# Gathers two steps ahead and merged query operations in the embedding, one normalisation for both halves in attention, and a second engine for low halves in the shared expert

**Trace summary.** How to read it: one execution, slowest core, us unless ns; L and a number is a source line. 1 busy time by engine, 2 the same in 40 slices (tenths; PEclk the granted TensorE clock), 3 DMA queues, 4 the chain that set the end, 5 groups by cost and what they waited for, 6 DMA issues and landing times. The chain is left out here.

```text
span 2746.7 us, 70845 instructions
## 1 busy us (share of the span) xinstructions
PE 2475.9 (90%) x28184; PEld 1979.4 (72%) x28184; DVE 1960.5 (71%) x4430; ACT 1536.8 (56%) x2107; POOL 1384.8 (50%) x1621
## 2 busy tenths in 40 slices
PE   5988688988988867999975999999999999999997
PEld 3555356666666647888853888888888888888886
DVE  6888699999999844878855656666666666666653
ACT  5777499899899923333322444444444444444443
POOL 6777236776776770000002555555556555555553
PEclk9999699999999978999986999999999999999998
DMA  4666566766676527223224443343434333434232
GB/s 139 199 199 194 129 141 163 157 164 161 158 165 160 131 75 232 73 78 93 74 59 124 77 80 54 71 78 79 79 78 83 75 72 54 82 75 82 43 50 24
DMA packets 245226, 295.65 MB, mean 108 GB/s; under 512 B 45344, under 2 KB 217760, under 8 KB 244896
## 3 DMA queue, kind: packets, MB, share of 16 engines
q1 hardware_dynamic: 189600, 221.87, 30.3%
q0 software_dynamic: 55296, 69.25, 14.9%
HBM read 185.61 MB, written 105.38 MB: 106 GB/s over the span
## 5 line engine op out<-in xcount | busy, mean ns | idle before, releaser
L971 PE MATMUL experts_gu_ps<-experts_chunks,experts_wgu 128*128 128x256 f16 x6144 | 704.5, 273 | 2.5 <-DVE experts_h L1023 1.5
L971 PEld LDWEIGHTS experts_gu_ps<-experts_chunks,experts_wgu 128*128 128x128 f16 x6144 | 599.8, 98 | 72.9 <-DVE experts_h L1023 1.8
L1600 POOL DMA_INDIRECT out<-experts_y,experts_ids x256 | 425.3, 1661 | 436.4 <-DVE experts_y L1700 377.9
L1009 ACT ACTIVATE experts_silu<-experts_gu_ps 128x512 f32<-128x512 f32 x384 | 208.6, 595 | 629.3 <-PE experts_gu_ps L976 629.3
L1023 DVE SCALAR_TENSOR_TENSOR experts_h<-experts_gu_ps,experts_silu 128x512 f32<-128x512 f32 x384 | 251.0, 686 | 423.6 <-PE experts_gu_ps L976 336.8
L992 PE MATMUL experts_y_ps<-experts_wd,experts_h_hi 128*128 128x192 f16 x3072 | 396.3, 246 | 0.8 <-DVE experts_h_lo L1029 0.8
L813 DVE TENSOR_SCALAR att_dist<-att_d_ps 128x512 f32<-128x512 f32 x576 | 375.9, 678 | 25.9 <-PE att_d_ps L706 15.3
L992 PE MATMUL experts_y_ps<-experts_wd,experts_h_lo 128*128 128x192 f16 x1536 | 377.9, 246 | 0.0
L1587 POOL DMA_INDIRECT experts_rows<-packs,experts_ids x256 | 272.2, 1063 | 153.4 <-issue 59.2
L1029 DVE TENSOR_TENSOR experts_h_lo<-experts_h,experts_h_hi 128x512 f16<-128x512 f32 x384 | 250.6, 688 | 47.9 <-ACT experts_h_hi L1016 40.8
L992 PEld LDWEIGHTS experts_y_ps<-experts_wd,experts_h_hi 128*128 128x128 f16 x3072 | 270.5, 98 | 13.3 <-issue 10.6
(11 more groups left out here) (212 smaller groups left out, 4741.8 us busy)
## 6 DMA issues: line engine op xcount, KB each, us to landing
att_moving<-stack SPq DMA_DIRECT2D x128, 192.0 KB
att_fixed<-stack SPq DMA_DIRECT2D x256, 96.0 KB
packs<-att_xpack SPq DMA_DIRECT2D x64, 224.0 KB, 3.1
gates_pack<-packs SPq DMA_DIRECT2D x32, 448.0 KB, 5.1
values<-emb_vals SPq DMA_DIRECT2D x64, 204.0 KB
att_vals<-values SPq DMA_DIRECT2D x64, 204.0 KB
h<-emb_h SPq DMA_DIRECT2D x64, 192.0 KB
att_hb<-h SPq DMA_DIRECT2D x64, 192.0 KB, 2.6
```

The lines of the kernel that those rows point to most:

```text
L971: pe.matmul(self.gu_ps[v][:, half, j, :], w[v][j][:, s, cols], chunks[v][:, x, tokens], start=j == 0 and c == 0, stop=False, skip_group_ch ...
L1009: self.nc.scalar.activation(self.silu[:, u % 2], self.gu_ps[u % 2][:, :, 0, :], ACT.Silu, scale=1.0 / SPLIT).then_inc(self.silu_done, 1)
L1600: nc.gpsimd.indirect_dma_start(out=out_dram, in_=y[:, a, s, :], in_offset=None, compute_op=ALU.add, out_offset=bass.IndirectOffsetOnAxis(a ...
```

**Old kernel.**

| stretch of the profiled execution, us | PE busy, us | DVE | ACT | POOL | PEclk |
|---|---|---|---|---|---|
| embedding, 130 to 200 | 62.20 | 58.07 | 54.13 | 55.02 | 1.00 |
| attention, 550 to 690 | 124.83 | 134.83 | 128.49 | 99.85 | 1.00 |
| shared expert, 1100 to 1200 | 97.27 | 81.45 | 36.04 | 0.00 | 1.00 |
| whole span, 2746.7 | 2475.9 | 1960.5 | 1536.8 | 1384.8 | 0.966 |

**Task.**

```python
w = round(clip(weight / ws, -127, 127))
h = take(w, x) * ws                              # embedding: 16384 rows of 192
n = layernorm(h)
Q, V = heads(n @ Wqk.T), heads(n @ Wv.T)
d2 = |Q_n|^2 + |Q_m|^2 - 2 Q_n . Q_m
attn = softmax(-sqrt(max(d2, 0)) / 4)
h = h + (attn @ V) @ W_out.T + b_out
x = layernorm(h)
scores = sigmoid(x @ gate_weight.T)              # 16 experts, each takes its 2048 best tokens
y[ids] += score * ((silu(x[ids] @ Wg.T) * (x[ids] @ Wu.T)) @ Wd.T)
out = h + y + (silu(x @ Ws_g.T) * (x @ Ws_u.T)) @ Ws_d.T
```

**Patch.** In the embedding the gathers are issued two steps ahead into three row buffers and read the ids in place, without a copy; the split of the normalised rows and all that follows it stands one step later. The queries lie as two halves of 96 rows rather than 128 and 64, so that square, copy, rest and store are one operation each; the square sums use a 96-column selector for both halves. In attention both halves of a sequence are transposed, then normalised by one reciprocal and one product; the transposed chunks lie in spare columns of two other PSUM tensors and are copied in two operations. In the shared expert GpSimd makes the low halves of odd units.

```diff
-        picked = m.sb("picked", [P, 2, STEPS], U32)
-        picked_done = m.sem("picked_done")
-        row = m.sb("row", [P, 2, STEPS, D], F32)
+        HALF = D // 2
+        ROWS_AHEAD = 3
+        row = m.sb("row", [P, ROWS_AHEAD, STEPS, D], F32)
...
+        xn = m.sb("xn", [P, 3, STEPS, D], F32)
         pack = m.sb("pack", [P, 2, STEPS, PACK], F16)
...
+        picks = m.sb("picks", [HALF, HD // 2, HEADS], F32)
+        q_parts = m.sb("q_parts", [HALF, 2, 2, 2, SEQ], F16)
+        q_sq = m.sb("q_sq", [HALF, 2, SEQ], F32)
         s_parts = m.sb("s_parts", [HEADS, 2, 2, SEQ], F16)
         vals = m.sb("vals", [P, 2, STEPS, VROW], F32)
         chunk_bank = m.bank("chunk_ps", F16)
         chunk_ps = chunk_bank[:].rearrange("p (c n) -> p c n", n=SEQ)
...
             def step(i):
-                t = i.back(-1)
-                if t.live(NB):
-                    a = t.slot(2)
-                    need(pool, scaled, t.times(1, -1))
-                    nc.gpsimd.tensor_copy(picked[:, a, :], ids_of(t)).then_inc(picked_done, 1)
-                    need(pool, picked_done, t.times(1, 1))
+                t = i.back(1 - ROWS_AHEAD)
+                if t.live(NB):
+                    a = t.slot(ROWS_AHEAD)
+                    need(pool, scaled, t.times(1, 1 - ROWS_AHEAD))
                     for s in range(STEPS):
+                        at = STEPS * t.c + s
                         nc.gpsimd.indirect_dma_start(
                             out=row[:, a, s, :], out_offset=None, in_=emb,
-                            in_offset=bass.IndirectOffsetOnAxis(ap=picked[:, a, s:s + 1], axis=0)).then_inc(got[a], 16)
-                t = i.back(1)
-                if t.live(NB):
-                    a = t.slot(2)
+                            in_offset=bass.IndirectOffsetOnAxis(ap=k["ids"][:, at:at + 1], axis=0)).then_inc(got[a], 16)
+                t = i.back(2)
+                if t.live(NB):
+                    a, x = t.slot(2), t.slot(3)
                     pool.wait_ge(hi_done, t.times(1, 1))
-                    nc.gpsimd.tensor_tensor(pack[:, a, :, D:2 * P], xn[:, a, :, P:D], pack[:, a, :, P:D], ALU.subtract)
-                    nc.gpsimd.tensor_tensor(pack[:, a, :, 2 * P:PACK], xn[:, a, :, 0:P], pack[:, a, :, 0:P],
+                    nc.gpsimd.tensor_tensor(pack[:, a, :, D:2 * P], xn[:, x, :, P:D], pack[:, a, :, P:D], ALU.subtract)
+                    nc.gpsimd.tensor_tensor(pack[:, a, :, 2 * P:PACK], xn[:, x, :, 0:P], pack[:, a, :, 0:P],
                                             ALU.subtract).then_inc(lo_done, 1)
 
-            def ids_of(t):
-                return k["ids"][:, STEPS * t.c:STEPS * t.c + STEPS]
-
-            run_steps(NB, 1, 1, step)
+            run_steps(NB, ROWS_AHEAD - 1, 2, step)
 
         @block.vector
         def _(dve):
             for a in range(2):
                 nc.vector.memset(vals[:, a], 1.0)
             nc.vector.memset(chunk_bank[:].bitcast(F32), 0.0).then_inc(set_up, 1)
+            dve.wait_ge(quarters, 2)
+            nc.vector.tensor_reduce(head_picks[:], wide_picks[:], AX.X, ALU.add).then_inc(quarters, 1)
...
-            def query_rest(t, half):
-                if t.live(NB):
-                    a, rows = t.slot(2), (P, REST)[half]
-                    if half == 0:
-                        dve.wait_ge(qhi_done, t.times(1, 1))
-                        need(dve, stack_out[a], t.use(2, 16 * WRITES))
-                    nc.vector.scalar_tensor_tensor(
-                        out=q_parts[0:rows, a, 1, half, :], in0=q_ps[a][0:rows, half, :], scalar=inv,
-                        in1=q_parts[0:rows, a, 0, half, :], op0=ALU.mult, op1=ALU.subtract).then_inc(qlo_done, 1)
+            def query_rest(t):
+                if t.live(NB):
+                    a = t.slot(2)
+                    dve.wait_ge(qhi_done, t.times(1, 1))
+                    need(dve, stack_out[a], t.use(2, 16))
+                    nc.vector.scalar_tensor_tensor(out=q_parts[:, a, 1], in0=q_ps[a][0:HALF], scalar=inv, in1=q_parts[:, a, 0],
+                                                   op0=ALU.mult, op1=ALU.subtract).then_inc(qlo_done, 1)
...
                 rounded_rows(i)
                 normalised_rows(i.back(1))
                 quantised_rows(i)
+                query_rest(i.back(5))
                 statistics(i)
-                query_rest(i.back(4), 0)
+                square_rest(i.back(6))
                 moments(i)
-                query_rest(i.back(4), 1)
-                square_rest(i.back(5))
-
-            run_steps(NB, 0, 5, step)
+
+            run_steps(NB, 0, 6, step)
...
-                    nc.scalar.activation(q_sq[:, 0, :], q_ps[a][:, 0, :], ACT.Square, scale=inv)
-                    nc.scalar.activation(q_sq[0:REST, 1, :], q_ps[a][0:REST, 1, :], ACT.Square,
-                                         scale=inv).then_inc(qsq_done, 1)
-                    need(act, stack_out[a], t.use(2, 16 * WRITES))
-                    for half, n in ((0, P), (1, REST)):
-                        last = nc.scalar.activation(q_parts[0:n, a, 0, half, :], q_ps[a][0:n, half, :], ACT.Copy, scale=inv)
-                    last.then_inc(qhi_done, 1)
+                    nc.scalar.activation(q_sq[:], q_ps[a][0:HALF], ACT.Square, scale=inv).then_inc(qsq_done, 1)
+                    need(act, stack_out[a], t.use(2, 16))
+                    nc.scalar.activation(q_parts[:, a, 0], q_ps[a][0:HALF], ACT.Copy, scale=inv).then_inc(qhi_done, 1)
...
-                keep_queries(i.back(4))
-                keep_values(i.back(4))
-                split(i.back(1))
-                keep_chunks(i.back(2))
-                keep_squares(i.back(5))
-
-            run_steps(NB, 0, 5, step)
+                split(i.back(2))
+                keep_queries(i.back(5))
+                keep_chunks(i.back(3))
+                keep_values(i.back(5))
+                keep_squares(i.back(6))
+
+            run_steps(NB, 0, 6, step)
...
-                t = i.back(2)
+                t = i.back(3)
...
-                t = i.back(4)
+                t = i.back(5)
                 if t.live(NB):
                     a = t.slot(2)
                     pe.wait_ge(qsq_done, t.times(1, 1))
                     need(pe, slo_done, t.times(1, -1))
-                    pe.matmul(s_ps[a], picks[:, 0, :], q_sq[:, 0, :], start=True, stop=False)
-                    pe.matmul(s_ps[a], picks[0:REST, 1, :], q_sq[0:REST, 1, :], start=False, stop=True).then_inc(s_mm, 1)
-
-            run_steps(NB, 0, 5, step)
+                    every = picks[:].rearrange("p d h -> p (d h)")
+                    pe.matmul(s_ps[a], every, q_sq[:, 0, :], start=True, stop=False)
+                    pe.matmul(s_ps[a], every, q_sq[:, 1, :], start=False, stop=True).then_inc(s_mm, 1)
...
-                t = i.back(4)
+                t = i.back(5)
...
-                    sp.wait_ge(qlo_done, t.times(2, 2))
-                    rows = stack_dram[seq_of(t)][0:2 * HD, :].rearrange("(c d) (h n) -> (d h) c n", c=2, h=HEADS)
-                    for half, n in ((0, P), (1, REST)):
-                        sp.dma_start(rows[half * P:half * P + n], q_parts[0:n, a, :, half, :]).then_inc(stack_out[a], 16)
-                t = i.back(5)
+                    sp.wait_ge(qlo_done, t.times(1, 1))
+                    rows = stack_dram[seq_of(t)][0:2 * HD, :].rearrange("(c f d) (h n) -> (d h) c f n", c=2, f=2, h=HEADS)
+                    sp.dma_start(rows, q_parts[:, a]).then_inc(stack_out[a], 16)
+                t = i.back(6)
...
-        x_ps = m.bank("x_ps")
-        c_ps = m.bank("c_ps", F16)[:].rearrange("p (c n) -> p c n", n=SEQ)
+        x_ps = m.ps("x_ps", [P, STEPS, 512], F32)
+        c_ps = [o_ps[:, 3, 0:P].bitcast(F16), o_ps[:, 3, P:SEQ].bitcast(F16), x_ps[:, 0, W:512].bitcast(F16)]
...
 
-            def turn_out(r, s):
+            def turn_out(r):
                 if r.live(NB):
-                    if s == 0:
-                        pe.wait_ge(o_done, r.times(1, 1))
-                        need(pe, h1_done, r.times(1, 0))
-                    else:
-                        pe.wait_ge(att_done, r.times(2, 1))
-                    for g in range(3):
-                        last = pe.transpose(x_ps[:, g * P:(g + 1) * P], o_sb[:, g, s * P:(s + 1) * P], k["eye32"][:])
+                    pe.wait_ge(o_done, r.times(1, 1))
+                    need(pe, h1_done, r.times(1, 0))
+                    for s in range(STEPS):
+                        for g in range(3):
...
 
             def turn_pack(r):
                 if r.live(NB):
                     pe.wait_ge(lo_done, r.times(1, 1))
-                    need(pe, chunks_done, r.times(1, 0))
+                    need(pe, chunks_done, r.times(2, 0))
+                    need(pe, o_done, min(r.c + 2, NB))
                     for s in range(STEPS):
                         for c in range(3):
-                            last = pe.transpose(c_ps[:, c, s * P:(s + 1) * P], pack[:, s, c * P:(c + 1) * P], k["eye16"][:])
```

(108 more changed lines are left out.)

9 lines of the change are left out of this document (4 added, 5 removed).

**After the run.** Run time went down by 1.4%.

The kernel takes 2707.55 us (median of 4 runs, 2705.08 to 2708.49) against 2746.22 us before (4 runs, 2741.65 to 2747.75), a ratio of 0.9856 with a 95% interval of 0.9841 to 0.9870: 38.7 us less. The profiled execution of after has a span of 2703.4 us.

What follows compares the result with a forecast made beforehand. Bounds taken: embedding GpSimd, then TensorE; attention VectorE; shared expert TensorE. Savings of 19, 9 and 1 us gave 2747 - 19 - 9 - 1 = 2718 us, range 2698 to 2742 us.

Steps and rivals of the forecast that it cites:

- Embedding, forecast 19 us: Embedding: a block would fall from 4.1 to 3.8 us, 64 x 0.3 = 19 us saved.
- GpSimd's side held it: Embedding before the change: GpSimd paces it, at 4.1 us a block.
- the copy of the ids and its wait were the price: Embedding: taking the ids' copy (0.21 us) and wait (0.27 us) from GpSimd frees about 0.5 us a block there.
- TensorE then sets the pace: Embedding after the change: with GpSimd relieved, TensorE limits the block, expected at 3.8 us.
- TensorE's floor of 3.7 us: Embedding: TensorE's own time a block without its wait for GpSimd's pack, (100 - 9.8) / 24.5 = 3.7 us.
- 0.1 us was added for the wider weights of the square sums: Embedding, TensorE: square sums keep their columns but load wider float32 weights, perhaps 0.1 us more.
- VectorE was said to lose instructions: Embedding: ScalarE and VectorE lose instructions too; no size was given.
- Attention, forecast 9 us: Attention, paced by VectorE (busy 96%): net 0.15 us a block, 64 x 0.15, about 9 us saved.
- The merge, priced at 0.35 us a block: Attention, VectorE: two reciprocals of 0.224 us and two products of 0.357 us become one each, saving about 0.35 us.
- The split chunk copy: Attention, VectorE: splitting the 0.545 us chunk copy in two gives back about 0.1 us of the saving.
- the stall behind six transposes: Attention: the clamp before the normalisation waits behind six transposes rather than three, costing another 0.05 to 0.1 us.
- The rival, wider weights and a stall in attention ending at 2766 us: Weights eat the embedding's gain; VectorE stalls 0.5 us a block in attention, 19 us net slower; chance of slower 0.07.

**Why the prediction's time was right and its pacing engine wrong.**

The time, 2707.55 us, lies within the 2698 to 2742 us that were given, 10 us below the likeliest case of 2718 us. The kernel became 38.7 us faster for two reasons. The embedding, 25.6 us shorter in the traces, needed both of its halves: earlier gathers to end the waits for GpSimd and for rows, and merged query operations, because without them both VectorE and TensorE were nearly full (69.38 and 68.25 of 70 us). Attention, 16.0 us shorter, was VectorE's: of the 16.8 us that attention's part by itself saved there, 15.0 us came back when only the merged normalisation was undone.

**Embedding, forecast 19 us, measured 25.6 us.** That GpSimd's side held it was right: with the query operations merged alone the kernel took 2750.66 us beside 2746.54 us, a block stayed at 4.09 us, and TensorE's wait for GpSimd's pack grew from 9.4 to 20.8 us in 100 us. That the copy of the ids and its wait were the price was only part of it: without them alone the kernel took 2741.81 us, 4.7 us less, and VectorE still waited 7.6 us in 100 us for its rows. That wait was gone once the gathers were issued two steps ahead.

**"TensorE then sets the pace" at 3.8 us a block: this step failed.** With the whole change VectorE sets it: it is busy 68.97 of 70 us, TensorE 65.83, and a block takes 3.60 us early and 3.82 us later. The product that makes h takes 0.43 us in the early stretch and 0.82 us in the later one, where it meets a subtraction of GpSimd. With that subtraction left out it took 0.41 us (median), a block 3.59 us and the kernel 2701.1 us, although TensorE's work was the same.

Two terms behind the step were wrong. TensorE's floor of 3.7 us was its time with unmerged queries, and 0.1 us was added for the wider weights of the square sums. But merging the query operations takes work from TensorE: alone, at an unchanged 4.09 us a block, it lowered TensorE's busy time from 62.20 to 55.72 of 70 us, 3.63 to 3.25 us a block. VectorE was said to lose instructions and was not priced: busy 58.07 of 70 us, 3.4 us a block, while it waited for rows, it needed more once it no longer waited, as some of its instructions grew beside GpSimd's. With the gathers ahead and the queries unmerged the kernel took 2737.66 us, a block 3.87 us, and VectorE was busy 69.38 of 70 us.

So the 3.8 us came out near the measured mean of 3.68 us by coincidence. The merged query operations, named only in passing, were nearly half of the embedding's gain: 11.7 us between the traces with and without them. Whether they count there by what they take from VectorE or from TensorE no run separates, as both were nearly full without them.

**Attention, forecast 9 us, measured 16.0 us in the traces; the change of attention alone brought 21.8 us.** The mechanism was right: with that change but two reciprocals and two products as before, the kernel took 2746.49 us beside 2748.74 us, and the gain was gone. The sizes were not. The merge, priced at 0.35 us a block, was worth 0.24 us: attention took 637.0 us with two reciprocals and two products and 622.0 us with one of each. The split chunk copy and the stall behind six transposes, priced together at 0.15 to 0.2 us a block against it, cost nothing: with both in place and only the merge undone, attention took 637.0 us beside 638.8 before. The copy itself grew by 0.15 us (414 + 280 - 545 ns). But the stall, the term that was mis-sized most, did not come: two clamps start before the transposes end and cover the rest of them, and VectorE's waits for fills fell from 12.3 us in 44.7 blocks to 9.5 us in 45.4. So 0.15 us a block were forecast and 0.25 us were measured.

**Shared expert, forecast 1 us, measured 0.0 us.** First to last output took 301.9 us before and after. TensorE's wait for VectorE stayed at 6.1 us in 280 us: it came 15 times in 43 pairs in both traces, so less load on VectorE did not change it; what sets it was not tried, and this part of the change was not run by itself. VectorE's waits for ScalarE grew instead (17.9 to 29.3 us).

**The rival, wider weights and a stall in attention ending at 2766 us, did not come.** The square sums' weight loads did grow, from about 90 to 163 ns each, but TensorE's busy time a block fell with the merge all the same, and attention did not stall.

The gathers alone, the merged queries alone and attention alone sum to -8.9 + 4.1 - 21.8 = -26.6 us, 12 us short of the whole. The 11.7 us by which the embedding is shorter with the merge behind the earlier gathers are of that size, and neither part shows them by itself; as each of these times is uncertain by a few us, the near match is not more than that.

**What to carry to other kernels.**

When the engine that paces a stage is relieved, price the engines next in line by what they will take then. The busy time of an engine that now waits can be too low, as its instructions can lengthen once others run denser beside them (VectorE here, 3.4 us a block and then full at 3.87); and the change itself may take work from the engine that you expect to pace next (TensorE here, 3.63 to 3.25 us a block). Two parts of a change that are each worth little may be two limits in a row, so test them together as well as alone. On an engine that is full, merging small instructions can pay: a product of 128x192 twice cost 714 ns, one of 128x384 once 557 ns. Of the 0.31 us that products and reciprocals together lost in such durations, 0.24 us reached the block.

**What the runs showed of the hardware that was not expected.**

Weight loads of 96 float16 columns took longer than those of 128: 123 ns on average with the change, against 98 ns for 128 columns, and 109 ns for 64, before it. The Trainium skill ("TensorE: Matmul & The Clock Gate", section "Weight-path perf modes — Fast Weight Load (FWL) and DoubleRow") says that the fast load is on when the number of weights is 128 and the type is not float32. By that rule, the trace agrees: 96 columns cost more than 128. In float32 the columns alone do not set the time either: loads of 96 took 162 to 163 ns, and those of 128 took 140 to 141 ns for attention's transposes and 192 ns for the products that count tokens beside the shared expert.

The same program settled in two rhythms within one execution, 3.60 and 3.82 us a block, by which instruction of VectorE met GpSimd's subtraction; each engine's list is the same for every block. With that subtraction left out, the product that makes h kept 407 ns and the block 3.59 us.
